# Early tiles read their columns from xT, new instruction lists for the beginning, and a last tile in two column parts

## The edit

Tiles 0 to 15 no longer copy their columns to xtTile: ScalarE and GpSimd read xT. SyncE's list is put in another order, with x of tiles 4 to 7 ahead of the states. Nine more of the 32 copies of transposed x go from ScalarE to VectorE, small extra matmuls (`busy(1)`) stand between the powers, and the lists of all engines for the beginning are rewritten. The last tile's FFN middle works on columns 0 to 383 and 384 to 703 as two parts, with banks that are free by then; the down projections of tiles 59 to 63 write to the layer's bank yb, and their transposes don't wait for the earlier tile's sum.

```diff
-    VECTOR_COPIES = (0, 28)
+    VECTOR_COPIES = (0, 2, 7, 9, 14, 15, 17, 19, 23, 25, 28)
...
+        TAIL = 5
+        def is_late(h, m):
+            return isinstance(h, int) and h * CHUNK + m >= TILES - TAIL
+        HALF = KDA * P
+        def is_last(h, m):
+            return isinstance(h, int) and h * CHUNK + m == TILES - 1
+        def halves():
+            return enumerate(((0, HALF), (HALF, FF)))
+        last_hm = [grid[:, 0:HALF], gu[:, 512:512 + FF - HALF]]
+        last_ht = [turned[:, 512:512 + HALF], turned[:, 0:HALF]]
+        def down_bank(h, m):
+            return yb[:, 0:H] if is_late(h, m) else db
+        def is_early(h, m):
+            return isinstance(h, int) and h * CHUNK + m < PEELED * CHUNK
+        def tile_columns(h, m):
+            if is_early(h, m):
+                return xT[:, h, m, :, :]
+            return xtTile[:, m % RING, :, :]
...
             sp.wait_ge(s_tDiag, 1)
             sp.wait_ge(s_pwc, POWER_COPIES[LOG_C + 1])
...
+            sp.dma_start(wg[:, full + 1:WG_ROWS, :],
+                         w_up[P - part:FF, :].rearrange("(r p) k -> p r k", p=P)).then_inc(s_wload[2], 16)
+            sp.dma_start(wX[:, WG_ROWS * H:].rearrange("p (r k) -> p r k", k=FF),
+                         w_down.rearrange("(r p) k -> p r k", p=P)).then_inc(s_wload[3], 16)
...
+            load_x(4)
+            load_x(5)
             sp.wait_ge(s_qpad0, 1)
...
+            load_x(6)
+            load_x(7)
+            for tile in range(RING):
+                sp.dma_start(xTile[:, tile, :], x_v[0, :, tile, :]).then_inc(s_ldx[tile], 16)
...
             def load_columns(h, m):
                 j, r = m % CHUNK, m % RING
+                if isinstance(h, int) and h * CHUNK + m < PEELED * CHUNK:
+                    return
+                sp.wait_ge(s_y, done(h, m - RING))
...
-            run(sp, [(load, 0), (store, 12)], RING)
+            load_tile(0, 4)
...
+            load_tile(0, 7)
+            load_states(0, 0)
...
+            load_states(0, 7)
+            run(sp, [(load_columns, 0), (load_states, 0), (load_tile, 0), (store, 12)], FILLED["sp"])
...
             def t_hi(h, m):
-                act.wait_ge(s_ldt[r], done_dma(h, m))
-                nc.scalar.copy(tHi[:, m % 2, :, :], xtTile[:, r, :, :]).then_inc(s_thi, 1)
+                if is_early(h, m):
+                    copied(act, 4 * h + m // 2)
+                else:
+                    act.wait_ge(s_ldt[m % RING], done_dma(h - PEELED, m))
+                nc.scalar.copy(tHi[:, m % 2, :, :], tile_columns(h, m)).then_inc(s_thi, 1)
...
             def h_hi(h, m):
                 act.wait_ge(s_t, done(h, m))
+                if is_last(h, m):
+                    for k in range(2):
+                        act.wait_ge(s_t, done(h, m) + k)
+                        nc.scalar.copy(htHi[:, m % 2, KDA * k:KDA * (k + 1), :].rearrange("p c k -> p (c k)"),
+                                       last_ht[k]).then_inc(s_hi, 1)
+                    return
...
                     pe.wait_ge(s_lo, done(h, m - 1))
-                    pe.wait_ge(s_r, done(h, m - 1))
+                    if not is_late(h, m - 1):
+                        pe.wait_ge(s_r, done(h, m - 1))
...
+                if is_last(h, m):
+                    split_products(to, terms[0:KDA], last=False)
+                    pe.wait_ge(s_lo, done(h, m) + 1)
+                    split_products(to, terms[KDA:], first=False, last=False)
...
```

More of the change, by code:

```diff
@@ L359, in _ @@
             load_x(3)
[L360 to L367, removed]
             sp.wait_ge(s_tDiag, 1)
@@ L385, in load_columns, with load_states @@
                 j, r = m % CHUNK, m % RING
+                if isinstance(h, int) and h * CHUNK + m < PEELED * CHUNK:
+                    return
+                sp.wait_ge(s_y, done(h, m - RING))
                 sp.dma_start(xtTile[:, r, :, :], xT[:, h + m // CHUNK, j, :, :]).then_inc(s_ldt[r], 16)
-            def load_states(h, m, parts=(0, 1, 2)):
+            def load_states(h, m):
                 j, r = m % CHUNK, m % RING
+                tile = h * CHUNK + m
                 cols = bass.ds((h + m // CHUNK) * P, P)
@@ L391, in load_states @@
                 rows = slice(N * (CHUNK - 1 - j), N * (CHUNK - j))
[L392 to L413, removed]
+                if not isinstance(tile, int) or tile >= RING:
+                    sp.wait_ge(s_y, done(h, m - RING))
@@ L414, in load, with load_tile @@
                 if isinstance(tile, int) and tile == PEELED * CHUNK - 1:
                     sp.wait_ge(s_states, PAIRS)
-                load_states(h, m)
+                for q, part_ in enumerate((statesHi, statesHi, statesLo)):
+                    if isinstance(tile, int) and tile == 0 and q % 2 == 0:
+                        sp.wait_ge(s_states if q else s_sthi, 1)
+                    sp.dma_start(as_f32(stTile[N * q:N * q + N, r, :]), as_f32(part_[rows, cols])).then_inc(s_ld[r], 16)
+            def load_tile(h, m):
+                j, r = m % CHUNK, m % RING
+                sp.wait_ge(s_xb, done(h, m - RING))
@@ L492, in t_lo @@
                 pool.wait_ge(s_thi, done(h, m))
-                nc.gpsimd.tensor_tensor(tLo[:, m % 2, :, :], xtTile[:, m % RING, :, :], as_f32(tHi[:, m % 2, :, :]),
+                nc.gpsimd.tensor_tensor(tLo[:, m % 2, :, :], tile_columns(h, m), as_f32(tHi[:, m % 2, :, :]),
                                         ALU.subtract).then_inc(s_tlo, 1)
@@ L507, in h_norm @@
                 pool.wait_ge(s_amh, done(h, m))
+                if is_last(h, m):
+                    for k, (a, b) in halves():
+                        nc.gpsimd.tensor_tensor(blocks(hx[:, m % 2, a:b]), blocks(hx[:, m % 2, a:b]),
+                                                each_block(hRc[:, m % 4, a // BLOCK:b // BLOCK], (b - a) // BLOCK),
+                                                ALU.mult).then_inc(s_xnh, 1)
+                    return
                 nc.gpsimd.tensor_tensor(blocks(hx[:, m % 2, :]), blocks(hx[:, m % 2, :]),
@@ L512, in h_scale @@
                 pool.wait_ge(s_gh, done(h, m))
-                nc.gpsimd.tensor_tensor(blocks(hq[:, m % 2, 0:KD[-1]]), blocks(hq[:, m % 2, 0:KD[-1]]),
-                                        each_block(hSc[:, m % 4, 0:KD[-1] // BLOCK], KD[-1] // BLOCK), ALU.mult)
+                low = HALF if is_last(h, m) else 0
+                if is_last(h, m):
+                    nc.gpsimd.tensor_tensor(blocks(hq[:, m % 2, 0:low]), blocks(hq[:, m % 2, 0:low]),
+                                            each_block(hSc[:, m % 4, 0:low // BLOCK], low // BLOCK),
+                                            ALU.mult).then_inc(s_qh, 1)
+                    pool.wait_ge(s_gh, done(h, m) + 1)
+                nc.gpsimd.tensor_tensor(blocks(hq[:, m % 2, low:KD[-1]]), blocks(hq[:, m % 2, low:KD[-1]]),
+                                        each_block(hSc[:, m % 4, low // BLOCK:KD[-1] // BLOCK], (KD[-1] - low) // BLOCK),
+                                        ALU.mult)
                 nb = REST // BLOCK
@@ L553, in _ @@
             pow2(0, 1)
+            x_scale(0, 0)
             pow1(0, 2)
-            x_scale(0, 0)
             t_lo(0, 4)
-            add_beta(0, 6)
+            pool.wait_ge(s_pow1, 3)
+            pool.wait_ge(s_tlo, 5)
+            w_twice()
             x_norm(0, 1)
             pow2(0, 2)
+            add_beta(0, 6)
             pow1(0, 3)
+            x_scale(0, 1)
             t_lo(0, 5)
-            x_scale(0, 1)
             add_beta(0, 7)
@@ L706, in h_abs @@
                     act.wait_ge(s_linkc[1], LINKS - 1)
+                if is_last(h, m):
+                    for k, (a, b) in halves():
+                        act.wait_ge(s_xnh, done(h, m) + k)
+                        nc.scalar.activation(last_hm[k], hx[:, m % 2, a:b], ACT.Abs, scale=MAGIC).then_inc(s_mh, 1)
+                    return
                 nc.scalar.activation(hm, hx[:, m % 2, :], ACT.Abs, scale=MAGIC).then_inc(s_mh, 1)
@@ L749, in _ @@
             powers(3)
+            g_copy()
+            xt_copy(1)
             powers(4)
-            xt_copy(1)
+            t_hi(0, 0)
             powers(5)
-            g_copy()
-            xt_copy(2)
+            t_hi(0, 1)
             xt_copy(3)
@@ L759, in _ @@
             powers(7)
+            xt_copy(6)
             w_abs(0)
-            xt_copy(6)
-            xt_copy(7)
             powers(8)
-            t_hi(0, 0)
-            t_hi(0, 1)
+            powers(9)
+            w_abs(1)
+            powers(10)
             xt_copy(8)
-            xt_copy(9)
-            w_abs(1)
             xt_copy(10)
             xt_copy(11)
-            powers(9)
-            w_hi(0)
             xt_copy(12)
             xt_copy(13)
-            powers(10)
-            xt_copy(14)
@@ L777, in _ @@
-            xt_copy(15)
-            w_hi(1)
-            w_hi(2)
             w_abs(2)
             sums_copy(0)
-            w_abs(3)
[L783 to L787, removed]
```

(265 more changed lines are left out.)

93 lines of the change are left out of this document (49 added, 44 removed).

## The computation

```python
def step(state, xb_t):
    state = state @ A.T + xb_t
    return (state, state)
states = scan(step, 0, x @ B.T)                        # along the sequence
out = layernorm(states @ C.T + x @ D.T) * gamma + beta
x = layernorm(x + out)
def fp4_linear(x, w):                                  # blocks of 16: scale = max|x| / 6,
    return fp4(x) @ fp4(w).T                           # values rounded to a grid of 8 magnitudes
h = silu(fp4_linear(x, w_gate)) * fp4_linear(x, w_up)
x = layernorm(x + fp4_linear(h, w_down))
```

## Where the time went without the edit

| what | value |
|---|---|
| time, median of 3 (lowest to highest) | 596.43 us (595.5 to 598.21) |
| profiled execution, its own time | 600.9 us |
| its span | 598.3 us |
| mean granted TensorE clock | 0.947 of full speed |
| busy: TensorE, VectorE, GpSimd, ScalarE | 556.8, 513.0, 493.2, 472.4 us |
| TensorE busy, 0 to 50 us | 31.27 us at clock 0.73 |
| TensorE busy, 80 to 90 us | 3.88 us at clock 0.53 |
| TensorE busy, 200 to 500 us | 300.00 us at clock 1.00 |
| TensorE busy, 590 to 598.3 us | 2.51 us at clock 0.71 |

### One profiled run, no edit

How to read it: one execution, slowest core, us unless ns; L and a number is a source line. 1 busy time by engine, 2 the same in 40 slices (tenths; PEclk the granted TensorE clock), 3 DMA queues, 4 the chain that set the end, 5 groups by cost and what they waited for, 6 DMA issues and landing times.

```text
span 598.3 us, 12712 instructions
## 1 busy us (share of the span) xinstructions
PE 556.8 (93%) x3665; PEld 495.7 (83%) x3665; DVE 513.0 (86%) x1228; ACT 472.4 (79%) x1422; POOL 493.2 (82%) x672
## 2 busy tenths in 40 slices
PE   7449949999999999999999999999999999999974
PEld 6346637799999999999999999999999999999863
DVE  5138536999999999999999999999999999999971
ACT  3245546688888888998888888888888888888753
POOL 2037346799999999999999999999999999998642
PEclk7757868999999999999999999999999999999996
DMA  8950011111111112111111111111111111100000
GB/s 292 408 123 2 7 50 49 39 41 47 57 58 58 58 48 60 54 56 55 51 53 56 56 56 56 56 56 56 56 56 56 56 56 55 53 21 18 19 27 35
DMA packets 38075, 38.33 MB, mean 64 GB/s; under 512 B 7008, under 2 KB 36768, under 8 KB 37024
## 3 DMA queue, kind: packets, MB, share of 16 engines
q1 hardware_dynamic: 38048, 38.00, 20.1%
HBM read 19.50 MB, written 8.39 MB: 47 GB/s over the span
## 4 chain that ended last, share of the span: by engine, by line
PE 80%; DVE 6%; SPq 6%; POOL 2%; DMA 2%; issue 2%; ACT 2%; POOLq 0%; DVEq 0%; ACTq 0%
PE gu L1331 39%; PE turned L1331 18%; PE yb L1331 7%; PE turned L1397 7%; PE turned L1357 2%; DMA xtTile<-xT 2%; SPq L394 1%; SPq L336 1%; PE yb L1345 1%; PE turned L1408 1%; PE turned L1407 1%; SPq L381 1%; DVE scratch L1026 1%; DVE scratch L1050 1%; DVE htLo L1055 1%
## 5 line engine op out<-in xcount | busy, mean ns | idle before, releaser
L1331 PE MATMUL gu<-wguHi,xtHi 128*128 128x512 f32 (+1 forms) x384 | 151.6, 395 | 1.4 <-DVE xtLo L1019 1.3
L1331 PE MATMUL gu<-wguLo,xtHi 128*128 128x512 f32 (+1 forms) x384 | 144.3, 376 | 0.0
L1331 PE MATMUL gu<-wguHi,xtLo 128*128 128x512 f32 (+1 forms) x384 | 144.3, 376 | 0.0
L1331 PE MATMUL turned<-wdHi,htHi 128*128 128x256 f32 x320 | 92.1, 288 | 3.8 <-DVE htLo L1055 3.8
L508 POOL TENSOR_TENSOR scratch<-scratch 128x704 f32<-128x704 f32 x64 | 92.1, 1440 | 2.9 <-DVE scratch L1040 2.2
L513 POOL TENSOR_TENSOR scratch<-scratch 128x640 f32<-128x640 f32 x64 | 82.0, 1281 | 12.1 <-DVE scratch L1050 12.1
L1331 PE MATMUL turned<-wdHi,htLo 128*128 128x256 f32 x320 | 91.6, 286 | 0.0
L1331 PE MATMUL turned<-wdLo,htHi 128*128 128x256 f32 x320 | 90.7, 283 | 0.0
L1331 PEld LDWEIGHTS gu<-wguHi,xtLo 128*128 128x128 f32 x384 | 72.5, 189 | 12.3
L1331 PEld LDWEIGHTS gu<-wguHi,xtHi 128*128 128x128 f32 x384 | 72.5, 189 | 11.1 <-DVE xtLo L1019 2.3
L1331 PEld LDWEIGHTS gu<-wguLo,xtHi 128*128 128x128 f32 x384 | 72.7, 189 | 8.2
(11 more groups left out here) (194 smaller groups left out, 1622.2 us busy)
## 6 DMA issues: line engine op xcount, KB each, us to landing
xT<-in_L_attn_x_dram SPq DMA_DIRECT2D x8, 1024.0 KB, 13.4
xtTile<-xT SPq DMA_DIRECT2D x64, 128.0 KB, 2.1
scratch<-in_L_attn_x_dram SPq DMA_DIRECT2D x64, 128.0 KB, 2.4
out_dram<-scratch SPq DMA_DIRECT2D x64, 128.0 KB, 1.9
stTile<-statesHi SPq DMA_DIRECT2D x128, 8.0 KB, 1.7
stTile<-statesLo SPq DMA_DIRECT2D x64, 8.0 KB, 1.7
scratch<-in_L_ffn_w_down_dram SPq DMA_DIRECT2D x1, 704.0 KB, 14.1
scratch<-in_L_ffn_w_up_dram SPq DMA_DIRECT2D x1, 640.0 KB, 12.8
```

The costliest lines, as they stand in the source:

```text
L1331: ins = nc.tensor.matmul(to, l, r, start=(first and q == 0), stop=(last and q == len(passes) - 1))
```

## Measured

Faster: a run takes 4.1% less time than it did.

The kernel with the change takes 572.92 us (median of 4, 570.52 to 576.06) against 597.32 us for the kernel before, run beside it: ratio 0.9591, 95% interval 0.9529 to 0.9652, or 24.4 us less. The prediction said 585 us with a range of 577 to 593 us: the direction was right, and the gain was more than twice the 11.3 us forecast.

The account below looks back on a forecast made before the run. TensorE was taken as busy without a gap from 120 to 560 us, so only beginning and end could gain: 6 + 3 + 2.3 = 11.3 us off 596.43 us, that is 585 us, range 577 to 593 us.

Parts of the forecast that it names:

- the size of the copy's wait: Beginning, ScalarE's split of tile 0's columns: reading xT directly removes the copy's 9.69 us wait, 6 us of it counted.
- The discount: Beginning: not all 9.69 us come back, as bulk loads must land and VectorE gets nine more copies; 6 us counted.
- x of tiles 4 to 7 ahead of the states: After the states, before tile 0's power on GpSimd: loading this x earlier gives an estimated 3 us back.
- named only as a risk: Beginning: SyncE's longer list, waiting on powers, and VectorE's extra copies delay weights or states, giving 600 us; slower 0.06.
- The end: Last tile's down projection: another bank saves 0.7 us, two column parts overlap half of 3.3 us, about 1.6 us.

## Afterwards

### Why the prediction was right in direction and wrong in size

**The main cause.** In the kernel before, ScalarE stood idle for 17.0 us in front of the split of tile 0's columns, which waited for a 128 KB copy from xT to xtTile queued behind the bulk loads. The other engines ran dry behind it (GpSimd waited 20.3 us for that split, VectorE 18.8 us and TensorE 15.7 us for ScalarE's next steps): from 25 to 36.6 us TensorE, VectorE, ScalarE and GpSimd were busy for 0.00 us. The change reads the columns from xT and takes the wait away. With that alone in the old kernel the time fell by 13.7 us (11.0 to 16.4) of the 24.4 us; with a wait of the same kind put into the new kernel (until the last bulk load of x has landed) 19.7 us were lost, for 20.98 us of idle time on ScalarE. In the traces 21.0 us of the 24.1 us by which the span fell lie ahead of tile 10's FFN.

**The step that failed: the size of the copy's wait.** The prediction had the mechanism, that the wait of ScalarE goes, but took the 9.69 us that the chain of waits shows for the copy as the whole wait and counted 6 us of it. That row is the time from the copy's issue to its landing. The chain follows SyncE's own list back from there, since SyncE issued the copy late, behind 34 other transfers; it doesn't say how long ScalarE had been out of work. ScalarE's own row did: idle for 16.97 us before that instruction. The rows by slices showed it as well: GpSimd 0 and VectorE 1 tenth busy from 15 to 30 us. In place of the 6 us, taking this wait away alone gave 13.7 us.

**The discount was wrong too.** The prediction took off 3.7 us because the bulk loads still have to land. They do, but the engines don't need all of them at that time: in the kernel after, TensorE was busy for 10.3 of the 11.6 us from 25 to 36.6 us, under the same loads. The other half of the discount, that VectorE carries the chain behind and has nine more copies, wasn't tried by itself; kernels with and without the nine copies had the same ratio to the kernel before, 0.9636 (see the sum below).

**x of tiles 4 to 7 ahead of the states: the right mechanism, a size that depends on the lists.** The prediction said 3 us. With the old lists of the other engines, direct reads and tMat's copies issued early, this step took the span from 579.0 to 574.8 us (4.2 us; 6 us by the ratios), as GpSimd lost its 4.15 us wait for that x. In the kernel after, asking for it late cost 1.8 us between states and first gate product, and the times can't tell it from nothing.

**tMat's copies: named only as a risk.** The prediction feared the waits in SyncE's longer list. That part helps: three copies of 2 to 6 KB no longer queue behind the bulk loads, the product that needs them ran 4.3 us earlier, and the states came 1.7 us earlier. By the times (ratio 0.9738 against 0.9771) it isn't told from nothing.

**The end: near in size, partly by luck.** The prediction said 2.3 us: 0.7 us for a bank that is free, and 1.6 us for two column parts whose transposes, high part and low part overlap. With the old end in the new kernel the time was 2.7 us longer, which the intervals don't tell from nothing; in the traces the old end took 3.8 us more from tile 61's FFN to the end of the span (28.54 against 24.72 us). The wait of 0.73 us for the bank went, as predicted. The idle time before the last down projection fell from 1.88 to 0.96 us, 0.9 us and not 1.6 us. The rest is TensorE's granted clock, which the prediction didn't have: the last six transposes took 0.82 us at 1.00 instead of 1.51 us at 0.50, and the 17 products behind them 2.30 us at 1.00 instead of 3.88 us at 0.53, together 2.3 us. The 17 products took 3.59 to 3.99 us in all five traces with the old end and 2.30 us in all three with the new one.

**The sum.** Direct reads 13.7, tMat's copies 2.0, x of tiles 4 to 7 6.1 and the end 2.7 us (all by steps of the ratio, on about 599 us) make 24.5 us against 24.4 us measured. That it closes says only one thing: with these three steps at the beginning and no new end the old lists had the ratio 0.9636, and so had the new kernel without its end. So the rewritten lists of the four engines, the nine copies moved to VectorE, the extra small matmuls and the rest of SyncE's new order together brought nothing that could be measured; the two intervals leave room for some 4 us either way, and each was not tried by itself. The traces don't favour the new lists: one and the same GpSimd step of tile 10 came at 159.72 us with the old lists and the three steps, and at 161.87 us in the new kernel without its end. Nor were the extra matmuls needed for TensorE's clock, which was 1.00 from 20 to 36.6 us with the old lists and the three steps too.

### What to carry to other kernels

Size a wait by the idle time of the engine that waited, from its own waits or timeline, not by the duration of the transfer in the chain: a late issue makes a wait longer than the transfer. Look in the rows by slices for stretches in which every engine is low while the DMA is full, and for the one engine that the others wait for; here 20.98 us of such a wait cost 19.7 us. A small on-chip copy on the path doesn't belong in the queue behind megabytes of loads: read the source directly, or issue it first. Compare two traces stage by stage from milestones: the difference of the spans hid about 1 us of the end's gain here, because the same loop ran that much longer in one of the two executions.

### What the runs showed of the hardware

A copy's time to land depended on what was queued before it: the 128 KB copies from xT to xtTile took 2.1 us at the median over the whole run before, and 9.0 us among the bulk loads (15 to 37 us); the 6 KB copy for tMat took 16.03 us among them in the kernel before with the direct reads alone. The Trainium skill, page "DMA: Bandwidth & Descriptors", section "Queues, rings and completion order", says that each DMA engine consumes descriptors in the order of its ring; this case's traces agree in that a copy issued behind more loads landed later, with those numbers; the rings themselves show in no run.

TensorE's granted clock in the first 20 us differed between runs of nearly the same list: 0.66 of full speed from 10 to 20 us in the kernel after, a mean of its two levels of 1.2 and 2.4 GHz, and 1.00, 2.4 GHz throughout, in the one with the late x loads. In the 10 us ahead of that, TensorE had done the same in both (8.39 and 8.37 us busy at a clock of 1.00). In the second the first half's states came 3.4 us earlier, which is more than the 2.0 us of tMat's copies or the 2.7 us of the end by the ratios.

At the end, TensorE's 17 products of the last down projection took 2.30 us at a granted clock of 1.00 behind 0.96 us of idle time (new end, three traces), and 3.59 to 3.99 us at 0.50 to 0.59 behind 1.88 us of idle time (old end, five traces). Which of the gaps before them decided the clock isn't shown. With the clock at 1.00 from 200 to 500 us the 49 tiles from 10 to 59 took 372.07 us in one execution and 373.04 us in another; the cause is open.
